# Expert bias folded into the contraction by replacing feature 0 of the normalised tokens, with the expert weights loaded ahead on SyncE's queue

## The chip, the cores and the metric

The kernel runs on one core of one Trainium2 chip. The metric is device time in microseconds (us), median of the runs. A profiled execution gives start and length of every instruction on each engine: PE (TensorE), DVE (VectorE), ACT (ScalarE), POOL (GpSimd) and SP (SyncE, which here only issues DMAs and waits).

## The reference

The block is a gated state-space layer followed by a mixture of eight small experts, for 4 batches of 256 tokens with 256 features. Only the second half is touched by the change:

```python
x = x + tanh(g_xattn[0]) * ssm(ctx_1024, layernorm(x), ...)      # in_proj, conv, silu, scan over 256 steps, 16 states
n = layernorm(x)                                                 # (x - mean) / sqrt(var + 1e-5), over 256 features
gate_logits = einsum('nsd,de->nse', n, gate_w) + gate_b          # 8 experts
_, top_idx = top_k(gate_logits, 2)
all_out = relu(einsum('nsd,edo->nseo', n, expert_w) + expert_b)  # (tokens, 8 experts, 256 outputs)
sel = take_along_axis(all_out, top_idx[..., None], axis=2)
x = x + tanh(g_ffn[0]) * sel.mean(axis=2)
```

A normalised token has mean zero over its 256 features, so feature 0 equals minus the sum of the other 255. That makes `n @ W` equal to the sum over features 1 to 255 of `n[d] * (W[d] - W[0])`, in which feature 0 does not occur.

## The kernel before, in words

**The head (0 to about 30 us).** SP's queue loads the inputs; ACT's queue loads the small vectors `vec`, the tokens `xs` (1 MB) and the bias `eb`. PE runs dummy matmuls (`keep_busy`, L1035) between the first projections. For batch 0 the value pair `vals` (delta and delta times u) is made on DVE in two halves (L820, L823, L830, L832, closed by the memset L834). Each half is then cut into three bf16 parts: `high` on ACT (L692), `rest` on POOL (L499), `mid` on ACT (L699), `low` on POOL (L509). Each part goes out to memory (`turn`) and comes back turned (`stack`), by DMAs that SP issues in `turn_parts(0)`. The first two steps of the scan use `vals` directly (L1070), the others need `stack` (L1067).

**The scan (about 22 to 167 us).** There are 4 batches of 8 steps, each of two banks of 512 columns, 64 banks in all. Per bank PE spreads `du_ps` and `delta_ps`, ACT makes `da` (L632), DVE multiplies (L843) and scans (L852). Per step POOL multiplies the states by C (L581, 128x1024) and PE sums them into `y_ps` (L1111).

**The experts.** An expert unit is one of 2 tiles x 8 experts of a batch. PE first adds the bias row by a bf16 matmul of `ones` with `eb_rows` (L1152), whose rows POOL and three DMAs prepare in the head, and then two fp32 matmuls (L1154, each in two passes, so four records). ACT applies ReLU and the mask (L736), which frees one of two `work` slots. POOL adds the experts up (L550, L559, L568, L571). Units of batches 0 to 2 are interleaved with the scan of the next batch by a written schedule. Units of batch 3 run alone after the scan, in the tail; for units 1 to 14 of these `biased_by_vector` is true: no bias matmul, DVE adds a bias row read from SBUF to the PSUM result (L921), ACT then does ReLU on the sum (L732), and DVE adds it onto `x1` (L969). SP loads the eight replicated bias rows for that in `repeat_bias`. L940 is DVE's finish of a tile of batch 1 or 2.

Each engine works its instructions in the order of its own program. In ACT's program `mid(0, 0)` stands ahead of `exp_delta(1)`:

```python
exp_delta(0)
mid(0, 0)
exp_delta(1)
```

and POOL's program of the head ends, before `rstd` and the states, with:

```python
for n in range(len(halves_of(0))):
    rest(0, n)
    low(0, n)
```

Of the kernel before, what the change touches and what calls it, by code (L numbers as in the profile page):

```python
# [20 lines left out]
BF16 = mybir.dt.bfloat16  # L21
# [75 lines left out]
FINISH_BEHIND = (1, 2, 10, 11)  # L97
AHEAD_OF_C = ('low',)
# [34 lines left out]


def biased_by_vector(b, unit):

    return b == NB - 1 and 0 < unit < UNITS - 1
# [59 lines left out]
def flamingo_block(nc, ctxt, inpt, xpt, dtwt, vecs, ident_in, pick_in, gather_in, direct_in, x_in, ew_in, eb_in, out):  # L197
    es = ExitStack()
    with es:
# [24 lines left out]
        eb = sb("eb", [P, NE * DI // P])  # L224
# [64 lines left out]
        ld_direct, ld_bias = sem("ld_direct"), sem("ld_bias")  # L289
        masked = sem("masked")  # L290
        ld_eb, ld_ew, eb_moved = sem("ld_eb"), sem("ld_ew"), sem("eb_moved")
# [3 lines left out]
        ones_made, eb_split, eb_cleared = sem("ones_made"), sem("eb_split"), sem("eb_cleared")  # L295
# [102 lines left out]

        block = es.enter_context(nc.Block())

        @block.sync
        def _(sp):
# [9 lines left out]
            sp.dma_start(ident[:], ident_in).then_inc(ld_sel, 16)  # L412

# [23 lines left out]
            def repeat_bias():  # L437

                sp.wait_ge(in_ready, H * NB // PAIR)
                sp.wait_ge(u_done, NB)  # L440
                sp.wait_ge(yz_done, 2)
                for e in range(NE):
                    row = eb_in.rearrange("(e q) j -> e (q j)", e=NE)[e:e + 1, :]
                    sp.dma_start(bias_rows(e), row.broadcast_to([P, DI])).then_inc(ld_bias, 16)

# [21 lines left out]
            sp.wait_ge(ld_bias, 16 * NE)  # L467
# [774 lines left out]
```

## Time and profile before

| | us |
|---|---|
| median of 3 runs | 202.4 |
| lowest and highest run | 202.22, 204.39 |
| the profiled execution | 201.7 |
| its span in the trace | 199.9 |
| PE, DVE, ACT, POOL busy in the span | 175.3, 174.8, 127.2, 122.4 |

The span leaves 1.8 us of the profiled execution around it. Busy shares are averages over stages in which different engines set the pace, so the rows below are read stage by stage. A matmul's record is longer than the distance to the next one, since matmuls overlap; what a matmul costs is read from start to start.

### The profile page before, as it was taken

To read this page: it belongs to the slowest core of one execution; us is meant where nothing else is said; L and a number is where in the kernel's file an instruction comes from. 1 tells how busy PE (TensorE), PEld (TensorE's weight loads), DVE (VectorE), ACT (ScalarE), POOL (GpSimd) and SP (SyncE) were. 2 spreads that over 40 slices of the span, in tenths; PEclk is the share of its full clock that TensorE was granted. 3 is DMA by queue.
4 is the path that set the end of the run, shared out by engine and by line. 5 is a ranking of instruction groups with operands and counts; after the bars stand their busy time and mean duration, and the time that the engine had idled before them with its cause. 6 is when DMAs were issued, how large, how long until landed. Compare 5 with 4: busy or idle time off the path is not lost.

```text
span 199.9 us, 3015 instructions
## 1 busy us (share of the span) xinstructions
PE 175.3 (88%) x984; PEld 100.6 (50%) x984; DVE 174.8 (87%) x300; ACT 127.2 (64%) x282; POOL 122.4 (61%) x95
## 2 busy tenths in 40 slices
PE   8699996469865889899898999999999999899993
PEld 7269761024220134433465556566565666677761
DVE  0795999999999999969999979988898796699994
ACT  2487669998945445866578486567578473334552
POOL 0051339559964957976799999999999591200000
PEclk9999996559755558965899999999999999999999
DMA  5900334923511021050010417400000000001020
GB/s 190 352 17 3 92 92 134 358 68 105 160 50 52 0 71 37 1 156 0 3 56 0 107 43 183 144 0 0 0 3 2 0 0 5 0 26 50 28 84 26
DMA packets 18368, 13.49 MB, mean 67 GB/s; under 512 B 1864, under 2 KB 17712, under 8 KB 18224
## 3 DMA queue, kind: packets, MB, share of 16 engines
q1 hardware_dynamic: 17024, 12.19, 20.3%
q10 hardware_dynamic: 1328, 1.10, 1.8%
q8 instruction: 8, 0.13, 0.3%
q14 instruction: 8, 0.07, 0.1%
HBM read 9.08 MB, written 4.19 MB: 66 GB/s over the span
## 4 chain that ended last, share of the span: by engine, by line
PE 30%; POOL 20%; DVE 19%; issue 15%; ACT 8%; DMA 6%; POOLq 1%; SPq 1%; DVEq 0%; ACTq 0%
PE work L1154 10%; POOL state L581 9%; DVE state L852 7%; DVE du_ps L843 4%; DMA ctx<-ctxt 3%; PE du_ps L1067 3%; PE y_ps L1111 3%; PE du_ps L1035 3%; ACT da L632 2%; PE delta_ps L1067 2%; PE work L1051 2%; POOL vals_rest L499 2%; ACT gate_z L647 2%; DVE x L969 2%; DVE relus L921 2%
## 5 line engine op out<-in xcount | busy, mean ns | idle before, releaser
L581 POOL TENSOR_TENSOR state<-state,c_rep 128x1024 f32<-128x1024 f32 x31 | 73.3, 2373 | 17.8 <-DVE state L852 17.6
L852 DVE TENSOR_TENSOR_SCAN state<-da,du_ps 128x512 f32<-128x512 f32 x64 | 77.3, 1210 | 0.1
L632 ACT ACTIVATE da<-delta_ps,a_neg 128x256 f32<-128x256 f32 x128 | 53.2, 472 | 18.9 <-PE delta_ps L1067 14.8
L1154 PE MATMUL work<-ew,xnt 128*128 128x256 f32 x256 | 64.8, 385 | 0.4
L843 DVE TENSOR_TENSOR du_ps<-du_ps,b_rep 128x512 f32<-128x512 f32 x64 | 43.6, 682 | 7.2 <-PE du_ps L1067 5.7
L1154 PEld LDWEIGHTS work<-ew,xnt 128*128 128x128 f32 x256 | 44.6, 193 | 9.8 <-DVE relus L921 2.0
L736 ACT ACTIVATE relus<-work,mask 128x256 f32<-128x256 f32 x50 | 23.8, 475 | 31.2 <-PE work L1154 25.4
L1067 PE MATMUL du_ps<-stack,spread 96*128 96x512 bf16 x60 | 27.4, 457 | 11.4 <-DVE state L852 9.5
L1067 PE MATMUL delta_ps<-stack,spread 96*128 96x512 bf16 x60 | 27.5, 459 | 0.0
L1111 PE MATMUL y_ps<-state,gather 128*32 128x256 f32 x256 | 23.6, 451 | 0.0
L1067 PEld LDWEIGHTS du_ps<-stack,spread 96*128 96x128 bf16 x60 | 6.3, 104 | 29.9 <-DVE state L852 17.0
L1051 PE MATMUL work<-u,w_xp 128*128 128x256 f32 (+1 forms) x48 | 13.5, 409 | 1.9 <-ACT u L638 1.9
L499 POOL TENSOR_TENSOR vals_rest<-vals,parts 128x1024 f32<-128x1024 f32 (+1 forms) x5 | 8.7, 1740 | 9.6 <-ACT parts L692 9.6
L1152 PE MATMUL work<-eb_rows,ones 128*128 128x256 bf16 x50 | 13.9, 279 | 0.2 <-ACT xnt L716 0.2
L1111 PEld LDWEIGHTS y_ps<-state,gather 128*32 128x32 f32 x256 | 5.6, 116 | 15.2 <-issue 13.4
L732 ACT ACTIVATE relus<-relus,mask 128x256 f32<-128x256 f32 x14 | 7.1, 508 | 7.0 <-DVE relus L921 7.0
L509 POOL TENSOR_TENSOR parts<-vals_rest,parts 128x1024 bf16<-128x1024 f32 (+1 forms) x5 | 8.7, 1745 | 4.2 <-ACT parts L699 4.2
L1051 PEld LDWEIGHTS work<-u,w_xp 128*128 128x128 f32 (+1 forms) x48 | 7.2, 162 | 7.0 <-issue 2.6
L1152 PEld LDWEIGHTS work<-eb_rows,ones 128*128 128x128 bf16 x50 | 4.9, 97 | 10.8 <-issue 8.1
L1035 PE MATMUL du_ps<-ones 128*128 128x128 bf16 x118 | 8.8, 242 | 1.0 <-POOL ones L474 1.0
L806 DVE SCALAR_TENSOR_TENSOR conv<-delta_ps,vec,conv 128x510 f32<-128x510 f32 (+2 forms) x6 | 4.1, 742 | 6.3 <-ACT conv L621 6.2
L1035 PEld LDWEIGHTS du_ps<-ones 128*128 128x128 bf16 x118 | 8.2, 110 | 2.0 <-POOL ones L474 1.0
(104 smaller groups left out, 211.2 us busy)
## 6 DMA issues: line engine op xcount, KB each, us to landing
turn<-parts SPq DMA_DIRECT2D x9, 256.0 KB, 2.6
stack<-turn SPq DMA_DIRECT2D x18, 128.0 KB, 2.9
ew<-ew_in SPq DMA_DIRECT2D x1, 2048.0 KB, 8.0
xs<-x_in ACTq DMA_DIRECT2D x1, 1024.0 KB, 8.4
out<-x SPq DMA_DIRECT2D x8, 128.0 KB, 1.7
turn<-parts SPq DMA_DIRECT2D x6, 128.0 KB, 1.9
stack<-turn SPq DMA_DIRECT2D x12, 64.0 KB, 2.2
ctx<-ctxt SPq DMA_DIRECT2D x2, 256.0 KB, 4.5
```

The lines of the kernel that those rows point to most:

```text
L499: nc.gpsimd.tensor_tensor(vals_rest[:, :, hs], vals[:, :, hs], parts[:, b % 2, 0, :, hs], ALU.subtract).then_inc(rest_done, 1)
L581: nc.gpsimd.tensor_tensor(strips, strips, c_wide, ALU.mult).then_inc(scaled, 1)
L632: ins = nc.scalar.activation(da[:, m % DA_RING, cols], delta_ps[:, m % 2, cols], ACT.Exp, scale=a_neg[:, at:at + 1])
L736: nc.scalar.activation(relus[:, tile % 2, e * DI:(e + 1) * DI], ps, ACT.Relu, scale=mask[:, b, unit // NE, e:e + 1]).then_inc(free_of("exp ...
L843: nc.vector.tensor_tensor(bank, bank, b_wide, ALU.mult).then_inc(dbu_done, 1)
L852: nc.vector.tensor_tensor_scan(state[:, m // NU % RING, cols], da[:, m % DA_RING, :], du_ps[:, m % DU_RING, :], 0.0, ALU.mult, ALU.add).th ...
L1035: nc.tensor.matmul(du_ps[:, DU_RING - 1, 0:P], ones[:], ones[:], start=True, stop=True)
L1051: ins = nc.tensor.matmul(ps[0:cols.stop - cols.start, :], w_xp[:, h, cols], u[:, b, h, :], start=(h == 0), stop=(h == H - 1))
L1067: return nc.tensor.matmul(bank, spread[:, k, :], stack[:, b % 2, which, strips, :], start=True, stop=True)
L1111: ins = nc.tensor.matmul(y_ps[j * STRIP:(j + 1) * STRIP, h, :], gather[:, k, :], state[:, i % RING, j * L:(j + 1) * L], start=False, stop= ...
L1152: nc.tensor.matmul(ps, ones[:], eb_rows[:, cols], start=True, stop=False)
L1154: ins = nc.tensor.matmul(ps, xnt[:, b, t, k, :], ew[:, k, cols], start=(k == 0 and rows), stop=(k == 1))
```

## The change

The bias no longer has instructions of its own. `xn[:, :, 0]` is set to 1.0 once by POOL and never written again (both normalising instructions write columns 1 to 255 only). POOL subtracts row 0 of each expert's weights from all rows (`shift_weights`, four pieces of 128x1024, placed by `SHIFT_FIRST = (3, 1, 0, 0, 0)`: three pieces ahead of `rest(0, 0)`, one ahead of `low(0, 0)`). Row 0 must therefore be on every partition: SP loads it replicated into `relus[:, 0, :]` (1 MB written), and the weights in four parts of 512 KB, all behind the inputs on SP's queue and ahead of `turn_parts(0)`. Then one DMA puts the bias into row 0 of the shifted weights. The gate weights are shifted by one small POOL instruction. Gone are the 50 bias matmuls, `add_bias` on DVE, the second kind of ReLU on ACT, `repeat_bias`, POOL's splitting of the bias and the clearing of `eb_rows`.

```diff
+SHIFT_PIECES = 4
+SHIFT_FIRST = (3, 1, 0, 0, 0)
+EW_PARTS = 2
+SHIFT_STEPS = ()
...
-def biased_by_vector(b, unit):
-
-    return b == NB - 1 and 0 < unit < UNITS - 1
...
+        first_rows = relus[:, 0, :]
+
+        def weights_part(n):
+
+            k, part = divmod(n, EW_PARTS)
+            width = NE * DI // EW_PARTS
+            return k, slice(part * width, (part + 1) * width)
...
             sp.dma_start(direct[:], direct_in).then_inc(ld_direct, 16)
             sp.dma_start(ident[:], ident_in).then_inc(ld_sel, 16)
 
+            sp.dma_start(first_rows, ew_in[0:1, 0, :].broadcast_to([P, NE * DI])).then_inc(ld_first, 16)
+            for n in range(2 * EW_PARTS):
+                k, cols = weights_part(n)
+                sp.dma_start(ew[:, k, cols], ew_in[:, k, cols]).then_inc(ld_ew[n], 16)
...
             turn_parts(0)
-            sp.dma_start(ew[:], ew_in).then_inc(ld_ew, 16)
-
-            sp.wait_ge(eb_split, 5)
-            sp.wait_ge(eb_cleared, 1)
-            for part in range(PARTS):
-                sp.dma_start(eb_rows[part:part + 1, :], ebp[:, part, :]).then_inc(eb_moved, 16)
+            sp.wait_ge(ew_shifted, SHIFT_PIECES)
+            sp.dma_start(ew[0:1, 0, :], eb_in).then_inc(ld_bias, 16)
...
-                    if task[0] == "gate" and task[1] == NB - 2:
-                        repeat_bias()
...
-            pool.wait_ge(ld_eb, 16)
-            nc.gpsimd.tensor_copy(ebp[:, 0, :], eb[:]).then_inc(eb_split, 1)
...
-            nc.gpsimd.memset(eb_rows[:], 0.0).then_inc(eb_cleared, 1)
+            nc.gpsimd.memset(xn[:, :, 0:1], 1.0).then_inc(xn_ones, 1)
             pool.wait_ge(ld_vec, 16)
-
+            nc.gpsimd.tensor_tensor(gate_w[:].rearrange("p k e -> p (k e)"), v("gate_w"), v("gate_w0"),
+                                    ALU.subtract).then_inc(gate_shifted, 1)
+
+            def shift_weights(n):
+
+                if n == 0:
+                    pool.wait_ge(ld_first, 16)
+                k, part = divmod(n, SHIFT_PIECES // 2)
+                width = NE * DI // (SHIFT_PIECES // 2)
+                cols = slice(part * width, (part + 1) * width)
+                pool.wait_ge(ld_ew[n * 2 * EW_PARTS // SHIFT_PIECES], 16)
+                nc.gpsimd.tensor_tensor(ew[:, k, cols], ew[:, k, cols], first_rows[:, cols],
+                                        ALU.subtract).then_inc(ew_shifted, 1)
...
             for n in range(len(halves_of(0))):
+                for piece in shifts[2 * n]:
+                    shift_weights(piece)
                 rest(0, n)
+                for piece in shifts[2 * n + 1]:
+                    shift_weights(piece)
                 low(0, n)
+            for piece in shifts[-1]:
+                shift_weights(piece)
...
-                    nc.scalar.activation(xn[:, t, :], x1[:, b, t, :], ACT.Identity, scale=rstd2[:, b, t:t + 1],
+                    nc.scalar.activation(xn[:, t, 1:], x1[:, b, t, 1:], ACT.Identity, scale=rstd2[:, b, t:t + 1],
                                          bias=bias2[:, b, t:t + 1]).then_inc(xn_done, 1)
...
-                if biased_by_vector(b, unit):
-                    await_read(act, "expert", b, unit)
-                    relu = relus[:, tile % 2, e * DI:(e + 1) * DI]
-                    nc.scalar.activation(relu, relu, ACT.Relu, scale=mask[:, b, unit // NE, e:e + 1]).then_inc(masked, 1)
-                    return
...
-                nc.vector.tensor_tensor(relu_of(b, t, e, e + 1), ps, bias_rows(e), ALU.add).then_inc(
-                    free_of("expert", b, unit), 1)
...
-                if not rows:
-                    nc.tensor.matmul(ps, ones[:], eb_rows[:, cols], start=True, stop=False)
                 for k in range(2):
-                    ins = nc.tensor.matmul(ps, xnt[:, b, t, k, :], ew[:, k, cols], start=(k == 0 and rows),
-                                           stop=(k == 1))
+                    ins = nc.tensor.matmul(ps, xnt[:, b, t, k, :], ew[:, k, cols], start=(k == 0), stop=(k == 1))
```

POOL's program in the head, before the change, from the memset of `ones` to the first `low`:

```order
L474 MEMSET ones 128x128
L477 CAST ebp<-eb 128x16 [waits ld_eb]
L479 ISA
L479 TENSOR_TENSOR eb_rest<-eb,ebp 128x16 [waits eb_split]
L481 CAST ebp<-eb_rest 128x16 [waits eb_split]
L483 TENSOR_TENSOR eb<-eb_rest,ebp 128x16 [waits eb_split]
L485 CAST ebp<-eb 128x16 [waits eb_split]
L486 MEMSET eb_rows 128x2048
L499 TENSOR_TENSOR vals_rest<-vals,parts 128x2x256 [waits high_done,ld_vec]
L509 TENSOR_TENSOR parts<-vals_rest,parts 128x2x256 [waits mid_done]
```

The same place with the change:

```order
L460 MEMSET ones 128x128
L462 MEMSET xn 128x2
L464 ISA
L464 TENSOR_TENSOR gate_w<-vec 128x16 [waits ld_vec]
L475 TENSOR_TENSOR ew<-ew,relus 128x1024 [waits ld_ew0,ld_first]
L475 TENSOR_TENSOR ew<-ew,relus 128x1024 [waits ld_ew1]
L475 TENSOR_TENSOR ew<-ew,relus 128x1024 [waits ld_ew2]
L487 TENSOR_TENSOR vals_rest<-vals,parts 128x2x256 [waits high_done]
L475 TENSOR_TENSOR ew<-ew,relus 128x1024 [waits ld_ew3]
L497 TENSOR_TENSOR parts<-vals_rest,parts 128x2x256 [waits mid_done]
```

Four instructions of 128x1024 now stand ahead of or between `rest(0, 0)` and `low(0, 0)`, and small ones and a memset have left.

SP's queue with the change, from the last part of the inputs to the first of `turn_parts(0)`:

```order
L407 DMA direct<-direct_in 128x1024
L408 DMA ident<-ident_in 128x128
L410 DMA relus<-ew_in 128x2048
L413 DMA ew<-ew_in 128x1024 x4
L424 DMA turn<-parts 128x2x256 [waits high_done]
L424 DMA turn<-parts 128x2x256 [waits mid_done]
L435 DMA stack<-turn 32x4x256 [waits turned_out0]
```

Before, the row `L451 DMA ew<-ew_in 128x4096` stood behind all of `turn_parts(0)`, and `relus<-ew_in` did not exist.

PE's program at the end, before the change (the last unit of batch 2 and the 16 of batch 3):

```order
L1152 MATMUL work<-eb_rows,ones 128x256
L1154 MATMUL work<-ew,xnt 128x256 x2
L1152 MATMUL work<-eb_rows,ones 128x256
L1154 MATMUL work<-ew,xnt 128x256 x30
L1152 MATMUL work<-eb_rows,ones 128x256
L1154 MATMUL work<-ew,xnt 128x256 x2
```

and with the change, from the turning of the last batch's `y` on:

```order
L1094 MATMUL work<-ident,ctx 128x128 x4
L1127 MATMUL work<-ew,xnt 128x256 x6
L1104 MATMUL work<-ident,xn 128x128 x4
L1127 MATMUL work<-ew,xnt 128x256 x2
L1115 MATMUL work<-gate_w,xnt 128x8 x4
L1127 MATMUL work<-ew,xnt 128x256 x38
```

The order of the units has stayed; only the bias matmuls between them have gone.

## Rows read from the trace of the kernel before

**Rows 1.** Stretches: length; busy PE, PEld, DVE, ACT, POOL; PE clock; DMA share; GB/s.

```profile
98.56:156.84 58.28, 55.85 (x360) 34.19 (x361) 53.40 (x83) 40.44 (x94) 56.60 (x44) 1.00 0.17 46
18.80:29.70 10.90, 10.90 (x52) 8.12 (x49) 9.33 (x30) 6.86 (x18) 3.71 (x4) 1.00 0.30 84
14.00:19.26 5.26, 5.26 (x67) 4.65 (x67) 3.59 (x12) 4.75 (x13) 0.00 (x1) 1.00 0.01 3
```

**Rows 2.** Timeline of the head: start us, us, engine, line, operation.

```profile
15.94 0.43 DVE L820 SCALAR_TENSOR_TENSOR sp_rest<-sp_one,sp_exp 128x256 f32<-128x256 f32 x1 [1.25 <-ACT sp_one L682]
...
17.32 0.42 DVE L832 TENSOR_TENSOR vals<-vals,u 128x256 f32<-128x256 f32 x1
...
18.86 1.08 PE L1070 MATMUL du_ps<-vals,direct 128*128 128x256 f32 x4
...
19.26 1.16 POOL L499 TENSOR_TENSOR vals_rest<-vals,parts 128x512 f32<-128x512 f32 x1 [6.20 <-ACT parts L692]
...
22.34 1.16 POOL L509 TENSOR_TENSOR parts<-vals_rest,parts 128x512 bf16<-128x512 f32 x1 [1.93 <-ACT parts L699]
...
29.42 0.39 PE L1067 MATMUL du_ps<-stack,spread 96*128 96x512 bf16 x1
```

**Rows 3.** Timeline, 32 to 47 us: instructions of DVE beside those of POOL.

```profile
32.48 5.11 POOL L581 TENSOR_TENSOR state<-state,c_rep 128x1024 f32<-128x1024 f32 x2
...
35.41 2.72 DVE L823 TENSOR_TENSOR sp_rest<-sp_ln,sp_rest 128x512 f32<-128x512 f32 x1
...
38.16 0.69 DVE L830 TENSOR_TENSOR vals<-sp_relu,sp_rest 128x512 f32<-128x512 f32 x1
...
41.52 2.35 POOL L581 TENSOR_TENSOR state<-state,c_rep 128x1024 f32<-128x1024 f32 x1 [3.93 <-DVE state L852]
```

**Rows 4.** One microsecond, columns as above; an issue; loads with us to landing.

```profile
9.00:10.00 1.00, 1.00 (x8) 0.43 (x7) 1.00 (x3) 0.91 (x2) 0.00 (x0) 1.00 0.94 342
```
```profile
4.30 0.44 SPq L411 DMA_DIRECT2D direct<-direct_in  x1
```
```profile
direct<-direct_in SPq DMA_DIRECT2D x1, 512.0 KB, 6.9
gate_z<-eb_in SPq DMA_DIRECT2D x4, 128.0 KB, 3.0
```

**Rows 5.** Single microseconds around changes of PE's granted clock, columns as above.

```profile
32.00:33.00 1.00, 0.47 (x2) 0.13 (x2) 1.00 (x3) 0.97 (x2) 0.92 (x3) 0.50 0.62 169
...
42.00:43.00 1.00, 1.00 (x4) 0.63 (x2) 1.00 (x2) 0.99 (x2) 1.00 (x1) 0.50 0.00 0
...
45.00:46.00 1.00, 1.00 (x5) 0.83 (x5) 0.99 (x3) 1.00 (x4) 1.00 (x1) 0.83 0.37 109
```

**Rows 6.** Bias matmuls: all, then two neighbours; DVE's waits, 94 to 166 us.

```profile
L1152 PE MATMUL work<-eb_rows,ones 128*128 128x256 bf16 x50 | 13.9, 279 | 0.2 <-ACT xnt L716 0.2
```
```profile
157.47 0.27 PE L1152 MATMUL work<-eb_rows,ones 128*128 128x256 bf16 x1
...
158.45 0.27 PE L1152 MATMUL work<-eb_rows,ones 128*128 128x256 bf16 x1
```
```profile
DVE du_ps L843 <- PE du_ps L1067: 4.2, 6, 1.0
```

**Rows 7.** POOL late in the scan, and where it waits for DVE.

```profile
159.19 2.35 POOL L581 TENSOR_TENSOR state<-state,c_rep 128x1024 f32<-128x1024 f32 x1 [2.34 <-DVE state L852]
```

**Rows 8.** Timeline of the tail.

```profile
184.10 0.42 DVE L921 TENSOR_TENSOR relus<-work,gate_z 128x256 f32<-128x256 f32 x1
...
185.35 0.42 DVE L921 TENSOR_TENSOR relus<-work,gate_z 128x256 f32<-128x256 f32 x1
...
188.79 0.42 DVE L921 TENSOR_TENSOR relus<-work,ctx 128x256 f32<-128x256 f32 x1
...
189.66 0.42 DVE L921 TENSOR_TENSOR relus<-work,gate_z 128x256 f32<-128x256 f32 x1
...
196.66 1.01 DVE L969 SCALAR_TENSOR_TENSOR x<-relus,half_tanh,x 128x256 f32<-128x256 f32 x2 [0.25 <-ACT relus L732]
```

More of the change, by code:

```diff
@@ L288, in flamingo_block @@
         ld_w, ld_xp, ld_vec, ld_sel, ld_x = sem("ld_w"), sem("ld_xp"), sem("ld_vec"), sem("ld_sel"), sem("ld_x")
-        ld_direct, ld_bias = sem("ld_direct"), sem("ld_bias")
-        masked = sem("masked")
-        ld_eb, ld_ew, eb_moved = sem("ld_eb"), sem("ld_ew"), sem("eb_moved")
+        ld_direct, ld_bias, ld_first = sem("ld_direct"), sem("ld_bias"), sem("ld_first")
+        ew_shifted, gate_shifted = sem("ew_shifted"), sem("gate_shifted")
+        ld_ew = [sem(f"ld_ew{n}") for n in range(2 * EW_PARTS)]
         turned_out = [sem(f"turned_out{part}") for part in range(PARTS)]
@@ L435, in gather_part @@
                                  source).then_inc(turned_in[parcels(b, n) - 1], 16)
[L437 to L444, printed above, removed]
             def store(b, t):
@@ L582, in scale_states @@
                                         ALU.mult).then_inc(scaled, 1)
+            shifts = [range(sum(SHIFT_FIRST[:n]), sum(SHIFT_FIRST[:n + 1])) for n in range(len(SHIFT_FIRST))]
             for n in range(len(halves_of(0))):
+                for piece in shifts[2 * n]:
+                    shift_weights(piece)
                 rest(0, n)
+                for piece in shifts[2 * n + 1]:
+                    shift_weights(piece)
                 low(0, n)
+            for piece in shifts[-1]:
+                shift_weights(piece)
             pool.wait_ge(z_vars, 1)
@@ L599, in _ @@
                     scale_states(i)
+                for n, step in enumerate(SHIFT_STEPS):
+                    if step == i:
+                        shift_weights(sum(SHIFT_FIRST) + n)
                 for task in SCHEDULE[NU * i] + SCHEDULE[NU * i + 1]:
@@ L911, in choose @@
                 nc.vector.tensor_tensor(mask[:, b], mask0[:], mask1[:], ALU.add).then_inc(masks_done, 1)
[L913 to L929 removed]
             def fold_late(b, t):
                 for e in (NE // 2 - 2, NE // 2 - 1):
[L934 removed]
+                    await_read(dve, "expert", b, t * NE + e)
                 link(nc.vector.tensor_tensor(relu_of(b, t, 0, 2), relu_of(b, t, 0, 2), relu_of(b, t, 2, 4), ALU.add))
@@ L967, in onto @@
                 t, e = divmod(unit, NE)
-                await_relu(b, unit)
+                await_read(dve, "expert", b, unit)
                 ins = nc.vector.scalar_tensor_tensor(out=x1[:, b, t, :], in0=relu_of(b, t, e, e + 1),
@@ L977, in _ @@
             run = {"delta": lambda b: delta_of(b, 0), "gate": gate, "residual": residual,
-                   "normalize": normalize_last, "choose": choose, "expert": add_bias, "fold_late": fold_late, "finish": finish, "combine": combine, "onto": onto}
+                   "normalize": normalize_last, "choose": choose, "fold_late": fold_late, "finish": finish, "combine": combine, "onto": onto}
             def z_stats(first, end):
@@ L1210 @@
         rows(g_xattn), rows(g_ffn), rows(L0_ffn_gate_b), halves(L0_ffn_gate_w),
+        rows(np.tile(np.asarray(L0_ffn_gate_w)[0], 2)),
         rows(np.arange(NE, dtype=np.float32)), rows(np.full(NB * H, -0.5, np.float32))], axis=1)
```

60 lines of the change are left out of this document (15 added, 45 removed).

## The prediction

> **What bounds the kernel now.** I read the stretches first, then the timeline of three places: the head, the scan with experts in it, the tail. In the head PE is busy for all of 18.80 to 29.70 and DVE for 9.33 of 10.90 us, while POOL works 3.71 us of it and nothing at all from 14.00 to 19.26 [rows 1]. The head is a relay: DVE makes `vals` (15.94 to 17.74), PE starts the first bank from them at 18.86, POOL makes `rest` at 19.26 and `low` at 22.34, and the first bank that needs the turned parts starts on PE at 29.42 [rows 2]. In the scan with experts, 98.56 to 156.84, POOL is busy 56.60 of 58.28 us, PE 55.85, DVE 53.40 [rows 1]: two engines at the limit, and whatever one gives, the other allows only in part. In the tail PE, DVE and ACT pass each unit on; nothing hides there.
>
> **What leaves, in the scan.** A bias matmul has a record of 279 ns, but matmuls overlap: from one unit's bias matmul to the next is 158.45 - 157.47 = 0.98 us [rows 6], and where units carry no bias the step is 189.66 - 188.79 = 0.87 us [rows 8]. So a bias matmul costs PE 0.11 us. There are 50 of them, 5.5 us of PE in all. Some 34 run while the scan of batches 2 and 3 goes on, 3.7 us. What this is worth there is read from who waits for PE: between 94 and 166 us DVE waits 4.2 us in six waits for `du_ps` [rows 6], none longer than 1.0. The units between two of those waits hand back 0.3 to 1.5 us, so nearly all of 3.6 us could go, if PE were the only limit. POOL is not relieved at all. Its one real gap in this stretch is 2.34 us, waiting for DVE before 159.19 [rows 7]; if DVE comes earlier that gap closes, and POOL's own end comes at most 2.3 us earlier, plus its scraps of 1.7 us (58.28 - 56.60) [rows 1]. I take -2.0 us, near the gap since POOL's total is the fuller of the two; bounds 0 and -3.6.
>
> **What leaves, in the tail.** Before, units 1 to 14 go PE, DVE (bias), ACT, DVE. DVE's two instructions per unit get in each other's way wherever a finish (L940) is also queued: the step between bias additions is then 185.35 - 184.10 = 1.25 us instead of 0.87 [rows 8], and that happens four times (0.38 each, 1.5 us). With the change PE feeds ACT directly, DVE has one instruction of 0.5 us per unit, and PE's 0.87 us sets the pace. Two bias matmuls in the tail (first and last unit) and about four of batch 2 behind the last gate leave too: 6 x 0.11 = 0.7 us. At the end, the last two additions ran as a pair of 1.01 us from 196.66 [rows 8], since the last unit's ReLU stood behind that of the unit before; one of them comes off the end, some 0.2 us. Sum -2.4, taken as -2.5 us; bounds -1.5 (half the stalls come back as waits for a slot) and -3.0. ReLU straight from PSUM or from SBUF costs ACT alike, and columns 1 to 255 cost what 256 do: nothing for either. The eight replicated bias loads leave at a time when nobody waits for a DMA: nothing.
>
> **What comes, in the head.** Four POOL subtractions of 128x1024. POOL's product of that shape takes 2.35 us [rows 3], so 9.4 us. They start when `first_rows` and the first part have landed. The inputs keep the DMA engines full to about 10 us (342 GB/s at a share of 0.94), and `direct`, one of the last, lands 6.9 us after its issue at 4.3, at 11.2 [rows 4]. The new 1.05 + 0.52 MB stand behind it and take 4.6 us at that rate, landed at 15.8; the engines were a little short of full, so I take 15.5. The other parts follow every 1.5 us, faster than POOL uses them up. Were these pieces alone on the chip, one and a half would fit POOL's idle time to 19.26 [rows 2], and the others would push `rest`, `mid` and `low`.
>
> They are not alone. [rows 3] show what POOL's two-input instructions do to DVE's: L823, which takes 0.69 us at this size when POOL is idle (L830 beside it), took 2.72 us from 35.41, starting inside the second of two POOL products (32.48 to 37.59) and ending 0.54 us behind its end. It waited for the whole rest of it. The page "SBUF — State Buffer" of the Trainium skill, section "Who interferes with whom", states this as a lock: a DVE instruction with two SBUF inputs and a GpSimd instruction that reads SBUF exclude each other for the whole instruction, whoever comes first. By that rule the trace agrees, with the 2.72 us; if the two shared the port evenly instead, the four DVE steps of 0.42 us would lose 1.7 us in sum, and the head would cost about 5 us in place of what follows.
>
> The four DVE steps of the first half of `vals` (15.94 to 17.74, 0.42 each [rows 2]) all read SBUF twice, and the three pieces run exactly there. One DVE step gets in between two pieces. So `vals` is done at 15.5 + 3 x 2.35 + 4 x 0.42 = 24.2 us in place of 17.8: +6.4. PE had 1 us to spare, being busy with dummy matmuls, so its first bank starts near 24.3 in place of 18.86: +5.4. `rest(0, 0)` moves from 19.26 to about 25.0, the fourth piece follows to 28.5, `low(0, 0)` ends near 29.7 in place of 23.5: +6.2. Queued behind on ACT: `exp_delta(1)` behind `mid(0, 0)`; on SP: the `turn` and `stack` DMAs behind `low`, for which PE's bank 4 waits.
>
> PE then stands idle from 19.0 to 24.3. The clock was at its lower level (0.50, 1.2 GHz) at 32 us, with PE busy 0.47 of that microsecond, and came back in the one from 45 (0.83) after some 3 us without a gap [rows 5]. So PE begins its 10.9 us of unbroken work at the lower level, and 4 us of it at half speed are 2.0 us lost: bank 4 is ready near 29.42 + 5.4 + 2.0 = 36.8, +7.4. DVE is late by 6.4 by itself and had about 0.9 us in hand between PE's bank 4 and its own use of it, which leaves it 6.5 late; its first scan, which has less in hand, is nearer to 7. I take +6.7 us. From there on DVE is the backbone, busy without a break, so nothing downstream absorbs this. The lower bound is +4.5: POOL's overrun of its idle window alone, 9.4 - (19.26 - 15.5) = 5.6, less about 1 us that the turned parts had in hand. The upper bound is +8.0: PE's lateness in full, and a DVE step held once more by `rest` or the fourth piece (0.6). The third side effect, `turn` DMAs behind 3.1 MB on the same queue, costs nothing: those bytes are through at 10 + 3.1/0.342 = 19.2 us, and the first `turn` is now issued near 25.
>
> **The sum.** Against the profiled execution of 201.7 us (span 199.9, 1.8 around it): +6.7 - 2.0 - 2.5 = +2.2, so 203.9. The median of the runs, 202.4, lies 0.7 above that execution, so the forecast is 204.6 us. A measurement of this kernel can tell about 1%, 2 us, from no change; this is just outside. Its own range is 202.5 to 206.7.
>
> **The rivals.**
>
> A deeper head, and no return: bank 4 comes late by all of PE's lateness, DVE stands, and the later scan, with POOL at 56.60 of 58.28 us, gives nothing for PE's relief. +8.0 - 0.4 - 1.5 = +6.1: 208.5. It decides if `vals` is done after about 25 us, since every wait behind is then PE's at 1.2 GHz. For it speaks POOL's load [rows 1], against it DVE's waits for PE, which are real [rows 6].
>
> The gains come whole and the head costs little, faster: the pieces run behind the DVE steps and not across them, so that only POOL's overrun counts, and PE's relief goes through to the end. +4.5 - 3.6 - 3.0 = -2.1, near 200.3. It decides if the first piece starts later than 17 us or DVE's steps come through beside POOL's. For it speak DVE's waits for PE [rows 6] and POOL's empty window [rows 1]; against it the 2.72 us of [rows 3].
>
> The head at its lower bound with middling gains: +4.5 - 2.0 - 2.5 = 0: 202.4, no change.
>
> The change doesn't do what it says on the queue: the replicated row is slow, like the replicated bias rows of 128 KB, which took 3.0 us to land [rows 4]. If 1 MB in this form moves at two thirds of the rate, the start is 17.0, two DVE steps get ahead, and `vals` is done near 17.0 + 7.1 + 0.8 = 24.9, about 0.7 us on top: 205.3.
>
> **How the numbers follow.** The forecast 0.47, the deeper head 0.18, the faster one 0.15, the mild head 0.12, the slow replicated row 0.08. Of the forecast's own range a little under half lies below 204.4 (202.4 + 1%), 0.22. Faster by over 1% (to 200.4): 0.15. Within: 0.22 + 0.12 + 0.03 = 0.37. Slower: 0.48. The range reaches from 200.0, which takes in most of the faster case, to 208.0, short of the deep end of the slower one.
>
> **What would show it.** In the changed trace: POOL's first piece starts near 15.5 us; L820 or L823 of batch 0 takes 2 us or more in place of 0.43; PE's first bank starts near 24; its granted clock is at the lower level there; bank 4 comes near 36.8. In the scan DVE's waits for `du_ps` fall from 4.2 us to under 2 while POOL's gap before its late product closes. In the tail units step by 0.87 us throughout. It is wrong if the pieces start well before 14 or DVE's steps keep their 0.42 us, if DVE later catches up part of the 6.7 us, or if the scan with experts shortens by 3 us or more.

## The result and the profile after

| | before | after |
|---|---|---|
| median, us | 202.28 (12 runs) | 204.76 (12 runs) |
| lowest and highest run | 201.57, 204.41 | 203.85, 205.23 |
| ratio of the times, 95% interval | | 1.0104 (1.007 to 1.0137) |
| profiled execution, its span | 201.7, 199.9 | 204.75, 203.0 |
| PE, DVE, ACT, POOL busy | 175.3, 174.8, 127.2, 122.4 | 173.6, 176.4, 127.0, 129.4 |
| mean granted clock of PE | 0.878 | 0.864 |

The forecast was 204.6. The changed kernel is 1.0% slower by the ratio and 2.5 us slower by the medians, and where the time went can be read by laying the two timelines on each other. Some executions here and below fall into a slower state, 2 to 4 us longer; the medians count them, the ratios leave them out.

**The head.** First the timeline of the changed kernel from 14 to 37 us, all engines: start us, us, engine, line, operation, and in brackets the idle time ahead of it with what ended it. It answers to [rows 2].

```profile
14.96 7.34 POOL L475 TENSOR_TENSOR ew<-ew,relus 128x1024 f32<-128x1024 f32 x3 [11.20 <-DMA ew<-ew_in]
16.28 1.32 DVE L812 SCALAR_TENSOR_TENSOR sp_rest<-sp_one,sp_exp 128x256 f32<-128x256 f32 x1 [1.25 <-ACT sp_one L679]
17.64 2.46 DVE L815 TENSOR_TENSOR sp_rest<-sp_ln,sp_rest 128x256 f32<-128x256 f32 x1
20.13 2.44 DVE L822 TENSOR_TENSOR vals<-sp_relu,sp_rest 128x256 f32<-128x256 f32 x1
22.61 0.42 DVE L824 TENSOR_TENSOR vals<-vals,u 128x256 f32<-128x256 f32 x1
...
23.30 2.04 PE L1044 MATMUL du_ps<-vals,direct 128*128 128x256 f32 x4 [4.07 <-DVE vals L826]
...
23.90 1.16 POOL L487 TENSOR_TENSOR vals_rest<-vals,parts 128x512 f32<-128x512 f32 x1 [1.60 <-ACT parts L689]
24.07 1.02 DVE L975 TENSOR_SCALAR a_neg<-a_exp 128x32 f32<-128x32 f32 x1
...
25.01 2.35 POOL L475 TENSOR_TENSOR ew<-ew,relus 128x1024 f32<-128x1024 f32 x1
...
28.59 1.16 POOL L497 TENSOR_TENSOR parts<-vals_rest,parts 128x512 bf16<-128x512 f32 x1 [1.23 <-ACT parts L696]
...
29.32 1.21 DVE L844 TENSOR_TENSOR_SCAN state<-da,du_ps 128x512 f32<-128x512 f32 x1
...
36.44 0.39 PE L1041 MATMUL du_ps<-stack,spread 96*128 96x512 bf16 x1
```

Three of DVE's steps of 0.42 us took 1.32, 2.46 and 2.44 us, each ending 0.3 us behind the end of one of POOL's three pieces (17.32, 19.82 and 22.30). `vals` is done at 23.03 where it was at 17.74. PE, idle for 4.07 us, starts the first bank at 23.30 (4.44 late). The first group of four matmuls takes 2.04 us, where it took 1.08 (the next two 1.91 and 1.83, for 1.03). The first scan starts at 29.32 where it started at 22.31: 7.01 us late. Even `a_neg`, a step with one input, took 1.02 us (0.16 before), held by `rest` until that ended at 25.06.

Single microseconds of the changed kernel; the columns are those of [rows 1], and the sixth number behind the stretch's length, past POOL's, is the clock. They answer to [rows 5].

```profile
20.00:21.00 1.00, 0.00 (x0) 0.00 (x0) 0.96 (x2) 0.00 (x0) 1.00 (x1) 1.00 0.00 0
22.00:23.00 1.00, 0.00 (x0) 0.00 (x0) 0.97 (x2) 0.00 (x0) 0.29 (x1) 0.50 0.00 0
27.00:28.00 1.00, 1.00 (x4) 0.82 (x3) 0.00 (x0) 0.84 (x3) 0.36 (x1) 0.50 0.00 0
28.00:29.00 1.00, 1.00 (x5) 0.81 (x5) 0.28 (x1) 0.51 (x1) 0.41 (x1) 0.77 0.00 0
29.00:30.00 1.00, 1.00 (x6) 0.90 (x5) 1.00 (x2) 0.42 (x2) 0.75 (x1) 1.00 0.44 131
```

While PE stood idle its clock went from 1.00 to 0.50 (1.2 GHz). It was still 0.50 at 27 us, with PE busy for the whole microsecond, and back at 1.00 (2.4 GHz) at 29.

**The scan.** Each of the 64 scans was compared with its counterpart before. Scans 0 to 39 stay 7.0 us late, to 0.05. Nothing in between catches up. Where experts are interleaved it falls: +6.47 at scan 51, +5.84 at 58, +5.35 at 62. POOL's last product, which DVE must wait for, starts at 170.02 where it was 163.54: 6.48 late, so POOL got back only 0.5. The product of the last step is DVE's own; it starts at 172.51 where it was 166.79: 5.72 late. The first row below is that product (L998), the second the same one before; then come the lines of the waits, 97 to 169 us (in total, times, longest), which answer to [rows 6], of the changed kernel.

```profile
172.51 1.23 DVE L998 TENSOR_TENSOR state<-state,c_rep 128x1024 f32<-128x1024 f32 x1 [0.46 <-POOL state L569]
```
```profile
166.79 1.23 DVE L1024 TENSOR_TENSOR state<-state,c_rep 128x1024 f32<-128x1024 f32 x1
```
```profile
POOL state L569 <- DVE state L844: 6.3, 3, 2.7
DVE du_ps L835 <- PE du_ps L1041: 2.6, 4, 1.3
```

DVE now stands 0.46 us for POOL's last product, and before it stood for nobody there: part of what DVE gained is lost to POOL again. DVE's waits for PE fell from 4.2 to 2.6 us, while POOL's waits for DVE's scans grew from 3.8 to 6.3. POOL's gap of [rows 7] did not close. This is the timeline of POOL and DVE around it, changed kernel:

```profile
162.04 1.30 POOL L547 TENSOR_TENSOR relus<-relus 128x512 f32<-128x512 f32 x1
162.19 1.17 DVE L897 CAST top_f<-top_at 128x4 f32<-128x4 uint32 x1
163.40 0.26 DVE L900 TENSOR_TENSOR mask<-vec,top_f 128x16 f32<-128x16 f32 x2
163.70 0.17 DVE L903 TENSOR_TENSOR mask<-mask 128x16 f32<-128x16 f32 x1
163.79 0.69 DVE L835 TENSOR_TENSOR du_ps<-du_ps,b_rep 128x512 f32<-128x512 f32 x1
164.39 1.21 DVE L844 TENSOR_TENSOR_SCAN state<-da,du_ps 128x512 f32<-128x512 f32 x1
...
165.68 2.35 POOL L569 TENSOR_TENSOR state<-state,c_rep 128x1024 f32<-128x1024 f32 x1 [2.34 <-DVE state L844]
```

The gap is 2.34 us to the hundredth, as before. DVE's cast of 128x4 numbers took 1.17 us and ended when POOL's adding up (L547) did. The same two instructions in the kernel before:

```profile
155.57 1.27 POOL L559 TENSOR_TENSOR relus<-relus 128x512 f32<-128x512 f32 x1
156.47 0.40 DVE L905 CAST top_f<-top_at 128x4 f32<-128x4 uint32 x1
```

There DVE came to the cast later, and it too ended with POOL's instruction (156.84), after 0.40 us. After that end DVE needs the same time in both for masks, `du_ps` and one scan, and POOL waits for that scan.

**The tail.** From L998 to the end of the last addition: 200.77 - 172.51 = 28.26 us, before 197.67 - 166.79 = 30.88. Of the 2.62 less, 0.72 lie ahead of DVE's product of `y_ps` with the gate (174.59 against 169.59, 5.00 late) and 1.90 behind it. Timeline of DVE at the very end, changed kernel, answering to [rows 8]:

```profile
196.83 0.48 DVE L943 SCALAR_TENSOR_TENSOR x<-relus,half_tanh,x 128x256 f32<-128x256 f32 x1 [0.31 <-ACT relus L728]
197.69 0.48 DVE L943 SCALAR_TENSOR_TENSOR x<-relus,half_tanh,x 128x256 f32<-128x256 f32 x1 [0.38 <-ACT relus L728]
...
200.29 0.48 DVE L943 SCALAR_TENSOR_TENSOR x<-relus,half_tanh,x 128x256 f32<-128x256 f32 x1 [0.38 <-ACT relus L728]
```

Units step by 0.86 or 0.87 us, one instruction of DVE each. In sum: +7.01 in the head, -1.29 in the scan, -2.62 from the last product on: +3.10 at the end of the profiled work.

### The profile page after: what moved, and what is told of

Same layout as the page of the kernel before. It is cut to its first block, busy times and chain, and to the rows that moved or that the text cites. A ratio compares the mean times of both kernels' runs of the same rounds, so it can differ in the third digit from the quotient of the medians.

```text
span 203.0 us, 2891 instructions
## 1 busy us (share of the span) xinstructions
PE 173.6 (86%) x934; PEld 100.9 (50%) x934; DVE 176.4 (87%) x286; ACT 127.0 (63%) x282; POOL 129.4 (64%) x95
## 4 chain that ended last, share of the span: by engine, by line
PE 32%; DVE 17%; POOL 13%; issue 13%; ACT 11%; POOLq 1%; DVEq 0%; ACTq 0%
PE work L1127 17%; DVE state L844 8%; POOL state L569 6%; DVE du_ps L835 4%; ACT da L629 4%; PE y_ps L1085 3%; PE du_ps L1041 3%; PE delta_ps L1041 2%; ACT gate_z L644 2%; POOL vals_rest L487 2%; PE du_ps L1044 2%; PE work L1115 2%; POOL relus L556 1%; POOL mask L529 1%; ACT relus L728 1%
## 5 line engine op out<-in xcount | busy, mean ns | idle before, releaser
L1127 PEld LDWEIGHTS work<-ew,xnt 128*128 128x128 f32 x256 | 46.3, 191 | 16.8 <-issue 8.1
L728 ACT ACTIVATE relus<-work,mask 128x256 f32<-128x256 f32 x64 | 30.3, 474 | 33.9 <-PE work L1127 29.6
L475 POOL TENSOR_TENSOR ew<-ew,relus 128x1024 f32<-128x1024 f32 x4 | 9.7, 2442 | 11.2 <-DMA ew<-ew_in 11.2
L943 DVE SCALAR_TENSOR_TENSOR x<-relus,half_tanh,x 128x256 f32<-128x256 f32 x16 | 7.7, 483 | 3.8 <-ACT relus L728 3.7
L1044 PE MATMUL du_ps<-vals,direct 128*128 128x256 f32 x16 | 5.9, 509 | 4.1 <-DVE vals L826 4.1
(95 smaller groups left out, 199.9 us busy)
```

What stands on the lines that cost most here:

```text
L728: nc.scalar.activation(relus[:, tile % 2, e * DI:(e + 1) * DI], ps, ACT.Relu, scale=mask[:, b, unit // NE, e:e + 1]).then_inc(free_of("exp ...
L1044: ins = nc.tensor.matmul(bank[:, n * L:(n + 1) * L], direct[:, k, j + n, :], vals[:, which, h, :], start=True, stop=True)
L1127: ins = nc.tensor.matmul(ps, xnt[:, b, t, k, :], ew[:, k, cols], start=(k == 0), stop=(k == 1))
```

## The experiments

Theory: the head's loss is DVE held by POOL's subtractions, with PE's lower clock behind it, and the gains behind are those of the removed matmuls and additions. Rivals: POOL's own lateness; the transfers ahead on the queue; a scan or tail that only looks shorter because all before it came late. All ran against the kernel before on the same chip. Kernels 2 and 4 leave row 0 in the weights, and kernels 5 and 6 leave biases out, so their outputs are not the reference's; they only measure time.

| kernel | median us (runs) | ratio to before, 95% |
|---|---|---|
| 1 subtractions spread | 198.24 (4) | 0.9777 (0.9696 to 0.9858) |
| 2 writes in their place | 199.06 (4) | 0.9808 (0.9727 to 0.989) |
| 3 PE kept busy | 202.52 (10) | 1.0004 (0.9959 to 1.005) |
| 4 no subtraction | 198.62 (4) | 0.9784 (0.9703 to 0.9866) |
| 5 scan's matmuls only | 200.16 (4) | 0.9898 (0.9825 to 0.997) |
| 6 tail's steps only | 200.44 (10) | 0.9912 (0.9872 to 0.9953) |
| 7 loads only | 201.87 (10) | 0.9986 (0.9957 to 1.0015) |
| 8 loads and pieces late | 200.97 (10) | 0.9939 (0.9912 to 0.9967) |
| 9 spread, no cast | 198.79 (6) | 0.9833 (0.9801 to 0.9865) |
| 10 changed kernel, no cast | 204.71 (6) | 1.0125 (1.0112 to 1.0138) |
| 11 spread, again | 198.43 (6) | 0.9803 (0.9787 to 0.9819) |

The kernel before was at 202.3 us beside kernels 1 to 4, 202.16 beside 5 to 8 and 202.05 beside 9 to 11.

**1. The subtractions spread** to places where DVE's next step reads PSUM or POOL would wait.

```diff
-SHIFT_FIRST = (3, 1, 0, 0, 0)
-SHIFT_STEPS = ()
+SHIFT_FIRST = (0, 1, 0, 1, 0)
+SHIFT_STEPS = (7, 13)
...
-            sp.wait_ge(ew_shifted, SHIFT_PIECES)
-            sp.dma_start(ew[0:1, 0, :], eb_in).then_inc(ld_bias, 16)
...
                         turn_parts(task[1])
+                        if task[1] == 2:
+                            sp.wait_ge(ew_shifted, SHIFT_PIECES)
+                            sp.dma_start(ew[0:1, 0, :], eb_in).then_inc(ld_bias, 16)
```

> The changed kernel with the four subtractions moved: none ahead of `rest(0, 0)`, one ahead of `low(0, 0)`, one ahead of `low(0, 1)`, one behind the states of step 7 and one behind those of step 13, where POOL waits 2 to 5 us for DVE; the bias DMA stands behind the turning of batch 2 on SP's queue. The loads stay where they are. If the loss of 7 us in the head comes from the subtractions' place (held DVE steps, idle PE, lower clock), the head goes back to within 1 us of the kernel before and the time falls to about 198.8, 3.5 us below the kernel before. If it comes from the 3 MB of loads ahead of the turning on SP's queue, the time stays near 204.8. If it is POOL's 9.7 us wherever they stand, it lands near 202 to 203.

198.24. POOL's timeline in this kernel's head:

```profile
19.11 1.16 POOL L488 TENSOR_TENSOR vals_rest<-vals,parts 128x512 f32<-128x512 f32 x1 [15.47 <-ACT parts L690]
20.23 2.35 POOL L476 TENSOR_TENSOR ew<-ew,relus 128x1024 f32<-128x1024 f32 x1
22.55 1.16 POOL L498 TENSOR_TENSOR parts<-vals_rest,parts 128x512 bf16<-128x512 f32 x1
26.23 1.16 POOL L488 TENSOR_TENSOR vals_rest<-vals,parts 128x512 f32<-128x512 f32 x1 [2.53 <-ACT parts L690]
27.34 2.36 POOL L476 TENSOR_TENSOR ew<-ew,relus 128x1024 f32<-128x1024 f32 x1
```

Two of the pieces stand where POOL waited for ACT; the other two stand in the scan, behind steps 7 and 13, where POOL waited for DVE. First one of those, then DVE's step beside the piece of 20.23:

```profile
65.08 2.35 POOL L476 TENSOR_TENSOR ew<-ew,relus 128x1024 f32<-128x1024 f32 x1
```
```profile
21.50 0.70 DVE L836 TENSOR_TENSOR du_ps<-du_ps,b_rep 128x512 f32<-128x512 f32 x1 [0.32 <-PE du_ps L1045]
```

DVE's step reads one input from PSUM and took the 0.70 us that it takes alone. The first scan is 0.21 us earlier than before, scan 62 is 1.84 earlier. All of the work is kept and its cost is gone, so it was the place. This is the fastest kernel of the case, 2.2% under the kernel before here and 2.0% as kernel 11.

**2. Writes in place of the subtractions**: POOL is occupied as long, but reads nothing. Row 0 is not subtracted here.

```diff
...
+                if n:
+                    pool.wait_ge(ew_shifted, n)
-                nc.gpsimd.tensor_tensor(ew[:, k, cols], ew[:, k, cols], first_rows[:, cols],
-                                        ALU.subtract).then_inc(ew_shifted, 1)
+                nc.gpsimd.memset(scratch[:], 0.0).then_inc(ew_shifted, 1)
```

> The changed kernel with each subtraction replaced by a POOL memset of 128x2700 bf16, about 2.35 us by the rate of the old memset of 128x2048 (1.80 us), at the same places and behind the same waits; row 0 is not subtracted from the weights. POOL is occupied as before but reads nothing. If DVE's two-input steps are held by POOL's reading, they take 0.42 us each again, PE's first bank starts near 19 with the clock at its upper level, and only the lateness of `low(0, 0)` is left: bank 4 some 2.5 us late instead of 7.0, time about 200.3. If it is POOL's occupation alone that costs the head, bank 4 stays 7 us late and the time at 204.8.

199.06, where I had expected 200.3. Timeline of POOL and DVE:

```profile
14.74 7.28 POOL L478 MEMSET scratch<- 128x2700 bf16 x3 [11.08 <-DMA ew<-ew_in]
```
```profile
16.24 0.43 DVE L814 SCALAR_TENSOR_TENSOR sp_rest<-sp_one,sp_exp 128x256 f32<-128x256 f32 x1 [1.28 <-ACT sp_one L681]
16.70 0.43 DVE L817 TENSOR_TENSOR sp_rest<-sp_ln,sp_rest 128x256 f32<-128x256 f32 x1
17.16 0.42 DVE L824 TENSOR_TENSOR vals<-sp_relu,sp_rest 128x256 f32<-128x256 f32 x1
...
19.07 0.52 DVE L977 TENSOR_SCALAR a_neg<-a_exp 128x32 f32<-128x32 f32 x1
```

Beside 7.28 us of POOL's writing DVE's steps kept their 0.43 us, and the first scan was 0.34 us late, 0.30 of which are already in DVE's start at 16.24. PE's bank 4 started at 30.84, 1.42 late (I had said 2.5), and scans up to 26 are at most 1.17 late. So the hold with what hangs on it is nearly all of the head's cost; POOL's own lateness is 0.4 us by the medians, 199.06 against the 198.62 of kernel 4. The page "SBUF — State Buffer" of the Trainium skill, section "Who interferes with whom", says that a DVE instruction with two SBUF inputs contends with a GpSimd instruction that reads SBUF, not with one that only writes; by that rule the trace agrees, 2.44 us beside the subtraction and 0.42 beside the write. It counts `cast` and `tensor_scalar` among the operations that can enter a mode using both port pairs, and so contend with GpSimd; `a_neg` at 0.52 beside a write, 1.02 beside `rest` and 0.16 alone fits that.

**3. PE kept busy** with dummy matmuls until `vals` comes; all subtractions in their places.

```diff
-BUSY_THEN = 16
+BUSY_THEN = 88
```

> The changed kernel with 72 more dummy matmuls (88 in place of 16) behind the last projection of the head, which fill PE's idle 4.1 us up to the first bank. If the lower clock costs about 2 us of the head, PE's first banks run at full speed and bank 4 is 5.2 to 5.5 us late instead of 7.0: time about 203.1. If DVE, late by itself, hides the clock, the time stays at 204.8; if the dummies run past the end of `vals`, it rises.

202.52, a little under the 203.1 expected. Timeline of PE:

```profile
18.41 5.08 PE L1009 MATMUL du_ps<-ones 128*128 128x128 bf16 x88
23.59 1.10 PE L1044 MATMUL du_ps<-vals,direct 128*128 128x256 f32 x4
24.53 1.03 PE L1044 MATMUL delta_ps<-vals,direct 128*128 128x256 f32 x4
...
34.42 0.38 PE L1041 MATMUL du_ps<-stack,spread 96*128 96x512 bf16 x1 [0.17 <-DVE state L844]
```

The first bank starts 0.29 us later than in the changed kernel, but its clock stays at 1.00, the first two groups take 1.10 and 1.03 us in place of 2.04 and 1.91, and the first scan starts at 27.32: 5.01 late and not 7.01. The lower clock cost the changed kernel 2.2 us (204.76 - 202.52). Of the 3.9 us that are left down to kernel 4's 198.62, 3.5 are the hold (down to kernel 2's 199.06) and 0.4 POOL's own lateness.

**4. No subtraction**: the loads are kept, row 0 is not subtracted, and what waited for the pieces waits for the loads.

```diff
...
-                nc.gpsimd.tensor_tensor(ew[:, k, cols], ew[:, k, cols], first_rows[:, cols],
-                                        ALU.subtract).then_inc(ew_shifted, 1)
```

> The changed kernel without the four subtractions and their waits; row 0 is not subtracted from the weights, all loads and the bias DMA stay. What is left is the gain by itself. If the gain is 1.3 us in the scan and 2.6 in the tail, the time is 202.3 - 3.9 = 198.4. If the loads ahead of the turning cost something, bank 4 is late and the time is above that; if the head's delay had hidden part of the gain, it is below 198.

198.62. The four subtractions where the change puts them cost 204.76 - 198.62 = 6.1 us; where kernel 1 puts them, nothing.

**5. The scan's bias matmuls alone left out**, in the kernel before.

```diff
-                if not rows:
+                bias = b == NB - 1 and not rows
+                if bias:
                     nc.tensor.matmul(ps, ones[:], eb_rows[:, cols], start=True, stop=False)
...
```

> The kernel before, with the bias matmuls of the units of batches 0 to 2 left out and nothing else changed: these units come out without the expert bias. Batch 3's tail is the kernel before's. The theory that the scan's gain was the missing TensorE work, held back only by POOL's gap at one place, expects what the changed kernel showed behind its late head: scans 1.3 us earlier by scan 62, 0.5 us more from the batch 2 units behind the gate, so 200.3 to 200.7. The rival, that the gain of 1.3 was not the matmuls but slack that a later head ate, expects no change: 202.3. My own prediction's step of 2.0 in the scan would give 200.0 or less.

200.16, 2.0 us under the kernel before. The profile shows scan 62 earlier by 1.30 us and, since this execution's first scan was 0.18 late, 1.5 net; the changed kernel had 1.7 there by the same measure (7.01 - 5.35). DVE's last product came at 165.83, 0.96 earlier, behind a wait of 0.43 us for POOL, and scans 28 to 39 had been 0.33 late: 1.3 won, as in the changed kernel. The rest lies with the units behind that product. The rival that only a late head let this stretch shrink falls.

**6. The tail's steps alone left out**, in the kernel before: neither bias matmul nor addition for batch 3.

```diff
-    return b == NB - 1 and 0 < unit < UNITS - 1
+    return False
...
-                rows = biased_by_vector(b, unit)
+                rows = b == NB - 1
```

> The kernel before, with neither the bias matmul nor VectorE's bias addition for the units of batch 3, whose biases are left out; their path is that of the changed kernel, and everything ahead of it is the kernel before's. The product to the end took 2.6 us less in the changed kernel, of which 0.7 lay ahead of the gate, where units of batch 2 go. If the tail's own 1.9 is from these removed operations, this gives 200.3. The rival, that the stretch to the end was shorter because the late head had moved loads and buffers, expects 202.3.

200.44, 1.7 us under. Kernels 5 and 6 together give back 3.7, as much as kernel 4 (202.3 - 198.62): the gains add up and do not depend on the head.

**7. The loads alone**, in the kernel before; PE's first unit waits for all of them.

```diff
+            sp.dma_start(relus[:, 0, :], ew_in[0:1, 0, :].broadcast_to([P, NE * DI])).then_inc(ld_first, 16)
+            for n in range(4):
+                part = slice(n % 2 * 1024, (n % 2 + 1) * 1024)
+                sp.dma_start(ew[:, n // 2, part], ew_in[:, n // 2, part]).then_inc(ld_ew, 16)
...
-            sp.dma_start(ew[:], ew_in).then_inc(ld_ew, 16)
```

> The kernel before, with the replicated row loaded as in the changed kernel and the expert weights in four parts ahead of the first turning transfers on SyncE's queue; nothing is subtracted and no bias is taken out, so the computation is that of the kernel before. The theory that the head's 7 us were the subtractions alone expects 202.3, at most 0.4 more. The rival, that the loads ahead delay the tokens or the turning, expects the first scan late by 1 us or more and 203.3 or more.

201.87, no difference. In its profile the first scan was 0.65 us late, 0.59 of it in DVE's first convolution step (6.81 against 6.22). By then the new loads were issued, from 5.19 on, so that profile alone does not clear them. But kernel 1, with the same loads, had that step at 6.15, and kernel 8, without them, at 7.28; the medians decide it.

**8. Loads behind `turn_parts(0)` and all pieces in the scan**, from kernel 1.

```diff
-SHIFT_FIRST = (0, 1, 0, 1, 0)
-SHIFT_STEPS = (7, 13)
+SHIFT_FIRST = (0, 0, 0, 0, 0)
+SHIFT_STEPS = (7, 8, 12, 13)
...
-            sp.dma_start(first_rows, ew_in[0:1, 0, :].broadcast_to([P, NE * DI])).then_inc(ld_first, 16)
-            for n in range(2 * EW_PARTS):
-                k, cols = weights_part(n)
-                sp.dma_start(ew[:, k, cols], ew_in[:, k, cols]).then_inc(ld_ew[n], 16)
...
             turn_parts(0)
+            sp.dma_start(first_rows, ew_in[0:1, 0, :].broadcast_to([P, NE * DI])).then_inc(ld_first, 16)
+            for n in range(2 * EW_PARTS):
+                k, cols = weights_part(n)
+                sp.dma_start(ew[:, k, cols], ew_in[:, k, cols]).then_inc(ld_ew[n], 16)
```

> The version with the four subtractions spread, with its weight loads put behind the first turning transfers and no piece subtracted in the head (two behind the first steps at 7 and 8, two at 12 and 13); all of the changed kernel's computation. If the hold costs only where VectorE has no slack, this is as fast as that version, 198.2, or up to 1 us slower where the last pieces hold the choice of experts or the first unit waits for them: 199.2. The rival, that the transfers ahead of the tokens cost something, expects it faster: 197.7.

200.97, 2.7 us over kernel 1, and a miss: 199.2 was the worst I had allowed. Timeline of this kernel:

```profile
92.75 2.35 POOL L476 TENSOR_TENSOR ew<-ew,relus 128x1024 f32<-128x1024 f32 x1
...
94.08 1.57 DVE L813 SCALAR_TENSOR_TENSOR sp_rest<-sp_one,sp_exp 128x512 f32<-128x512 f32 x1
...
95.13 0.25 SPq L449 DMA_DIRECT2D ew<-eb_in  x1
...
95.68 2.72 DVE L816 TENSOR_TENSOR sp_rest<-sp_ln,sp_rest 128x512 f32<-128x512 f32 x1
...
96.83 2.05 PE L1128 MATMUL work<-ew,xnt 128*128 128x256 f32 x4 [3.38 <-issue]
```

Scan 30 is 0.38 us late against the kernel before and scan 31 is 3.30 late: 2.9 us in one place, about the distance to kernel 1. Two things happen there. The first is the hold once more: the pieces have pushed POOL's products back, the last piece and the product behind it (95.06 to 97.85) now run beside two steps of DVE that read SBUF twice, and these take 1.57 and 2.72 us for 0.67 and 0.69 before: 2.9 us. The second is a chain: the last piece ends at 95.10, SP issues the bias DMA at 95.13, and the first unit's matmuls start 1.70 us later, PE having stood still for 3.38 us. PE's matmuls for scan 31 then start at 98.67 and not at 96.18. DVE does not wait for them, so the hold stands last; without it, by an estimate from these starts, the chain would have cost about 2.5 us by itself. No run here separates the two. I had weighed POOL's time and neither of them. A piece can also come too late.

**9 and 10. Without the cast** of the chosen indices on DVE (the masks are compared with the integers as they are), in kernel 1 and in the changed kernel. **11** is kernel 1 again, beside them.

```diff
-                link(nc.vector.tensor_copy(top_f[:], top_at[:, :, 0:2]))
...
-                    last = nc.vector.tensor_tensor(m[:], iota, top_f[:, :, place:place + 1].broadcast_to([P, NT, NE]),
+                    last = nc.vector.tensor_tensor(m[:], iota, top_at[:, :, place:place + 1].broadcast_to([P, NT, NE]),
```

> The version with the four subtractions spread, and VectorE's cast of the chosen indices left out for batches 2 and 3: the masks are compared with the indices as they are, so the result is the same. In that version the cast of batch 2 took 1.20 us, held by GpSimd, and GpSimd's next state product then waited 2.34 us for the scan behind it. If that hold is what kept GpSimd's wait open, the product starts 0.8 to 1.2 us earlier, scan 62 too, and the time is 1 us under that version's: 197.2 against 198.2. The rival, that TensorE or another held step is late next, expects under 0.3 us.

> The changed kernel with that cast left out in the same way and nothing else. It took 1.17 us there, at 162.19, and GpSimd waited 2.34 us for the scan behind it. My prediction of 2.0 us in the scan needed GpSimd to run on behind its adding up; 1.3 came. If the cast is the reason, the product at 165.68 starts 0.8 to 1.2 us earlier and the time falls from 204.8 to about 203.9. The rival, another wait in its place, expects 204.5 or more.

> The version with the four subtractions spread, unchanged, beside the one without the cast on the same chip: 198.2 again, and all the theories expect it within 0.3 of that.

198.79, 204.71 and 198.43: no gain in either, as the rivals had it. Timeline of DVE and of POOL in kernel 10:

```profile
162.37 1.24 DVE L899 TENSOR_TENSOR mask<-vec,top_at 128x16 f32<-128x16 f32 x2
```
```profile
162.22 1.27 POOL L547 TENSOR_TENSOR relus<-relus 128x512 f32<-128x512 f32 x1
165.62 2.36 POOL L569 TENSOR_TENSOR state<-state,c_rep 128x1024 f32<-128x1024 f32 x1 [2.14 <-DVE state L844]
```

The hold passed to the next step: the pair of mask instructions took 1.24 us in place of 0.26, ending with POOL's L547 again, and POOL's gap fell by 0.2 us, about what the cast takes alone (0.17). The first part of my explanation stands (POOL holds DVE's step there), the second falls (that the cast was to blame). Until POOL's adding up ends, DVE cannot pass; then POOL waits for DVE. Moving the adding up behind that product was not tried.

## Why the prediction was right, and where it was not

**The number**: 204.6 and 204.76 lie closer than the terms do, and that is luck. By the medians the head cost 6.1 us and not 6.7, and the gains were 3.7 and not 4.5 (kernel 4); the two errors cancel. The profiles, where the terms sum to +3.10 and not +2.2, were taken 0.6 us under the median before and at the median after.

**The pieces' start**: 15.5 was forecast, 14.96 came. The loads moved at 369 to 435 GB/s in the single microseconds from 9 to 15, where I had taken 342.

**The hold**: right as a mechanism, shown by kernels 1, 2 and 4. I had DVE's steps add 0.42 us each to POOL's pieces and `vals` at 24.2; the three pieces took 7.34 us in a row, only 0.3 over 3 x 2.35 in sum, and `vals` came at 23.0. `rest` came at 23.90 (25.0), `low` ended at 29.75 (29.7).

**The clock**: 2.0 forecast, 2.2 measured by kernel 3, and PE's first bank at 0.50 as said. Bank 4 came at 36.44 (36.8).

**The head's sum**: +6.7 forecast; +7.01 on the first scan, +6.67 without the 0.34 by which this execution's DVE was late at L812 (16.28 against 15.94), and 6.1 by the medians of kernel 4. That it never shrinks by itself was right to 0.05 us over 40 scans. Its parts were off against each other: PE's lateness at its first bank was 4.4 and not 5.4, but I had taken 7 for the first scan alone and 6.5 for what follows, with 0.9 us that DVE had in hand; it stayed at 7.0, so nothing of that slack was returned.

**The head's lower bound failed.** "POOL's overrun of its idle window alone, 9.4 - (19.26 - 15.5) = 5.6, less about 1 us" was put at +4.5. Kernel 2 is this very case, POOL occupied and DVE free, and shows 0.0 to 1.2 us in its scans and 0.4 by the medians. The overrun was mis-sized: `low` started 3.05 us late there (25.39 against 22.34), since the fourth piece fell mostly into the 1.93 us for which POOL waits for `mid` in any case, and bank 4 only 1.42. The rival built on it, 200.3, was therefore too slow: kernel 2 measured 199.06, under the low end of my range.

**The scan, -2.0, failed in its reason and its size.** "If DVE comes earlier that gap closes": it did not, 2.34 us before and after. The term measured 1.3 us at DVE's last product, in the changed kernel and in kernel 5. POOL bounds it: it got back only 0.5 us and DVE stood 0.46 for it at the end. DVE's waits for PE fell to 2.6 and not under 2. The gap's length was never PE's to give: it is the time from the end of POOL's adding up through DVE's masks, `du_ps` and one scan, and kernel 10 changed it only by the step that it took out.

**The tail, -2.5**: 2.6 from the last product on, steps of 0.87 throughout. Of that 1.7 to 1.9 belong to batch 3 (kernel 6 and the timeline) and 0.7 to the units of batch 2. ACT's ReLU took 0.51 us from SBUF before and 0.47 from PSUM, and normalising 255 columns took the 0.59 us of 256: nothing, as said.

**The queue**: the loads ahead cost nothing, as said; kernel 7 shows it with 201.87 against 202.16. The rival of the slow replicated row falls, with the first piece at 14.96.

## What to carry to other kernels

Before giving an idle engine new work, look at who runs beside it: four POOL instructions of 2.35 us cost 6.1 us beside DVE's two-input steps and nothing beside its reads of PSUM and in POOL's own waits. Follow too what hangs on the last of them, and what the pushed-back POOL work will run beside: in kernel 8 both went wrong. A gap is only closed by relieving what it really waits for, and if the waiting engine itself holds the other, an earlier third engine closes nothing.

## What the runs showed of the hardware that I had not expected

A hold falls on very small steps with one input too: 128x32 `a_neg` took 1.02 us beside a POOL reader and 0.52 beside a POOL write, for 0.16; a 128x4 cast took 1.17 us.

PE's clock can differ with nothing changed. Kernel 6 is the kernel before up to batch 3, and its first scan came 0.16 us later. The same microsecond, first of the kernel before, then of kernel 6:

```profile
46.00:47.00 1.00, 1.00 (x12) 0.29 (x10) 1.00 (x2) 0.44 (x2) 1.00 (x2) 1.00 0.53 148
```
```profile
46.00:47.00 1.00, 1.00 (x4) 0.63 (x3) 1.00 (x1) 0.47 (x2) 1.00 (x2) 0.50 0.70 191
```

The clock was 1.00 there in the one and 0.50 in the other, and from scan 9 on the scans were 0.94 us late, later 0.62 and 0.45, instead of 0.15. Kernel 4 shows the same step at the same scan (0.28 to 1.06). Together with the start of the first DVE step (6.15 us in the profile of kernel 1 and 7.83 in that of kernel 11, the same kernel) this says that a difference of up to 1.7 us between two profiles can be chance, and that only the medians decide it.
